# Splitting the expert weights during the first attention, and a new TensorE order in the first routing

## What was changed

The split moves into the first attention, in 64 chunks of 128x256. In step u ACT rounds chunk u-8 into one of four small buffers, POOL subtracts chunk u-11 in place (POOL's steps run up to two ahead), and ACT issues the store of chunk u-10's low part to DRAM and rounds that chunk of `w13` in place. The routing loads the low parts back with 8 DMAs. In the routing PE does the counts first, then both folds, and spreads keys and values evenly: one event after every third pair. The expert weights' softmax moves ahead in DVE and ACT. The bias of the values is no longer a matmul of one row for each value block: it is written once as row 77 of `v1`, and the second attention multiplies with 78 rows, its `prT` holding ones in that row.

```diff
 attention0_phase
+        low = [sb(f"low{i}", [P, CHUNK], F32R) for i in range(4)]
+        T_HIGH, T_LOW, T_ROUND = 8, 9 + LEAD, 10
+        def chunk_at(u, skew):
+            i = u.shift(-skew)
+            return i if i.within(CHUNKS) else None
+        def chunk(i):
+            return g.w13[:, bass.ds(i.n * CHUNK, CHUNK)]
...
+            for st in low_st:                                   # sync, at the end
+                sp.wait_ge(st, CHUNKS // 4 * 16)
...
+                i = chunk_at(u, T_LOW)                          # gpsimd
+                if i is not None:
+                    pool.wait_ge(w_high, i.n + 1)
+                    pool.tensor_tensor(low[i.mod(4)][:, :], chunk(i), low[i.mod(4)][:, :], ALU.subtract).then_inc(w_low, 1)
...
+                i = chunk_at(u, T_HIGH)                         # scalar, first in the step
+                if i is not None:
+                    if i.loop is None and i.off == 0:
+                        act.wait_ge(s_w13, E0 * 16)
+                    wait(act, low_st[i.mod(4)], i.div(4).n * 16)
+                    act.activation(low[i.mod(4)][:, :], chunk(i), ACT.Copy).then_inc(w_high, 1)
...
+                i = chunk_at(u, T_ROUND)                        # scalar, last in the step
+                if i is not None:
+                    act.wait_ge(w_low, i.n + 1)
+                    act.dma_start(g.w13_low_d[:, bass.ds(i.n * CHUNK, CHUNK)], low[i.mod(4)][:, :].bitcast(F32))\
+                        .then_inc(low_st[i.mod(4)], 16)
+                    act.activation(chunk(i).bitcast(F32R), chunk(i), ACT.Copy).then_inc(w_round, 1)
...
+CHUNKS = 64
+CHUNK = E0 * DC * 2 * M0 // CHUNKS
 Router.vector
+        weights(dve, link)
         dve.wait_ge(self.s_count, 1)
...
-        weights(dve, link)
         dve.wait_ge(self.s_pair, NT * K + 1)
 KeysValues.values
-            pe.matmul(out, g.ones[0:1, 0:LK], self.vb[0:1, :], start=True, stop=False)
             for c in range(DC):
...
-                                 start=False, stop=(c == DC - 1))
+                                 start=(c == 0), stop=(c == DC - 1))
-class Split:
...
 route0_phase
         def _(sp):
-            sp.wait_ge(kv.f_mm, kv.FOLDS)
+            n = E0 * DC * 2 * M0 // LOW                         # LOW = 8
+            for i in range(LOW):
+                sp.dma_start(g.w13_low[:, i * n:(i + 1) * n].bitcast(F32), g.w13_low_d[:, i * n:(i + 1) * n]).then_inc(s_low, 16)
+            sp.wait_ge(kv.f_out, kv.FOLDS)
+            sp.dma_start(g.v1[LK:LK + 1, :].rearrange("p (b d) -> p b d", d=D),
+                         kv.vb.unsqueeze(1).broadcast_to([1, NB, D])).then_inc(s_vb, 16)
...
+            sp.wait_ge(s_vb, 16)
+            sp.wait_ge(s_low, 16 * LOW)
...
         def _(act):
+            act.wait_ge(r.s_wdiff, 1)
+            act.activation(r.wexp[:, :], r.wsum[:, :], ACT.Exp).then_inc(r.s_wexp, 1)
             kv.folded(act)
             for event in range(kv.events):
-                split.scalar(act, event)
                 kv.scalar(act, event)
-            act.wait_ge(r.s_wdiff, 1)
-            act.activation(r.wexp[:, :], r.wsum[:, :], ACT.Exp).then_inc(r.s_wexp, 1)
...
-            split.gpsimd(pool)
...
         def _(pe):
             PAIRS = NT * K0
+            EACH = PAIRS // kv.events
+            r.tensor_counts(pe)
             kv.fold_keys(pe)
-            r.tensor_counts(pe)
             kv.fold_values(pe)
-            kv.keys(pe, 0, len(kv.pieces))
             r.tensor_table_open(pe)
             for i in range(PAIRS):
                 r.tensor_table(pe, At(None, 0, i))
-                if (i + 1) % (2 * PAIRS // NB) == 0:
-                    kv.values(pe, i // (2 * PAIRS // NB))
+                if (i + 1) % EACH == 0 and i // EACH < kv.events:
+                    n = i // EACH
+                    if n < len(kv.pieces):
+                        kv.keys(pe, n, n + 1)
+                    else:
+                        kv.values(pe, n - len(kv.pieces))
             r.tensor_table_close(pe)
 attention1_phase
-                    pe.matmul(ps_wo[p][:, 0:D], prT[p][0:LK, :], g.v1[0:LK, bass.ds(b.n * D, D)], start=False, stop=True)\
+                    pe.matmul(ps_wo[p][:, 0:D], prT[p][0:LK + 1, :], g.v1[0:LK + 1, bass.ds(b.n * D, D)],
+                              start=False, stop=True)\
```

More of the change, by code:

```diff
@@ L505, in attention0_phase @@
         ix = [sb(f"ix{i}", [P, 8], U32) for i in range(2)]
-        s_w, s_next = sem("s_w"), sem("s_next")
+        low = [sb(f"low{i}", [P, CHUNK], F32R) for i in range(4)]
+        s_w, s_next, s_w13, w_high, w_low, w_round = (sem(n) for n in (
+            "s_w", "s_next", "s_w13", "w_high", "w_low", "w_round"))
         s_x, x1_st, xn_st = ([sem(f"{n}{i}") for i in range(2)] for n in ("s_x", "x1_st", "xn_st"))
+        low_st = [sem(f"low_st{i}") for i in range(4)]
         v_ready = sem("v_ready")
@@ L545, in _ @@
             for e in range(E0):
-                sp.dma_start(g.w13[:, e * n:(e + 1) * n], g.ins["w13"][:, e * n:(e + 1) * n]).then_inc(s_next, 16)
+                sp.dma_start(g.w13[:, e * n:(e + 1) * n], g.ins["w13"][:, e * n:(e + 1) * n]).then_inc(s_w13, 16)
             def tile(s):
@@ L565, in _ @@
                 sp.wait_ge(xn_st[p], NT // 2 * 16)
-            sp.wait_ge(s_next, (12 + E0) * 16)
+            sp.wait_ge(s_next, 12 * 16)
+            for st in low_st:
+                sp.wait_ge(st, CHUNKS // 4 * 16)
         @block.gpsimd
@@ L1123, in route0_phase @@
         kv = KeysValues(nc, ctx, sem, g, g.bank[5:7], g.bank[7])
-        split = Split(sem, g.w13[:, :], g.w13_low[:, :], 16)
-        s_w2, s_beta = sem("w2"), sem("s_beta")
+        s_w2, s_beta, s_low, s_vb = (sem(n) for n in ("w2", "s_beta", "s_low", "s_vb"))
+        LOW = 8
         block = ctx.enter_context(nc.Block())
@@ L1156, in _ @@
         def _(act):
+            act.wait_ge(r.s_wdiff, 1)
+            act.activation(r.wexp[:, :], r.wsum[:, :], ACT.Exp).then_inc(r.s_wexp, 1)
             kv.folded(act)
             for event in range(kv.events):
-                split.scalar(act, event)
                 kv.scalar(act, event)
-            act.wait_ge(r.s_wdiff, 1)
-            act.activation(r.wexp[:, :], r.wsum[:, :], ACT.Exp).then_inc(r.s_wexp, 1)
-        @block.gpsimd
-        def _(pool):
-            split.gpsimd(pool)
         @block.tensor
@@ L1365, in attention1_phase @@
         x3, xm, xmT = ring("x3_", [P, D]), ring("xm", [P, D]), ring("xmT", [P, D])
-        s_w, s_next = sem("s_w"), sem("s_next")
+        s_w, s_next, pr_ones = sem("s_w"), sem("s_next"), sem("pr_ones")
         passed = [sem(f"passed_{n}") for n in ("dve", "pool", "act")]
@@ L1441, in _ @@
         def _(dve):
+            for i in range(2):
+                dve.memset(prT[i][:, :], 1.0).then_inc(pr_ones, 1)
             dve.wait_ge(s_w, 4 * 16)
@@ L1524, in step @@
                     wait(act, wo_mm, t.shift(-1).n)
+                    if t.loop is None and t.off < 2:
+                        act.wait_ge(pr_ones, t.off + 1)
                     act.activation(prT[p][0:LK, :], ps_t[0:LK, 0:P], ACT.Copy).then_inc(p_out, 1)
@@ L2096, in __init__ @@
         self.x1, self.x2, self.x3, self.xs = (scratch[n] for n in ("x1", "x2", "x3", "xs"))
-        self.xn, self.xn4, self.y0, self.y1, self.beta = (scratch[n] for n in ("xn", "xn4", "y0", "y1", "beta"))
+        self.xn, self.xn4, self.y0, self.y1, self.beta, self.w13_low_d = (
+            scratch[n] for n in ("xn", "xn4", "y0", "y1", "beta", "w13_low"))
 def program(nc, dram_in, out, scratch):
@@ L2220 @@
     out = nc.dram_tensor("out", (NTOK, D), F32, kind="ExternalOutput").ap()
+    low_d = nc.dram_tensor("t_w13_low", (P, E0 * DC * 2 * M0), F32, kind="Internal").ap()
     scratch = {n: nc.dram_tensor("t_" + n, s, F32, kind="Internal").ap() for n, s in (
         ("x1", (NTOK, D)), ("xn", (NTOK, D)), ("y0", (NS0 * P, D)), ("y1", (NS1 * P, D)), ("x2", (NTOK, D)), ("x3", (NTOK, D)), ("xn4", (NTOK, D)), ("xs", (NTOK, D)), ("beta", (1, NB * LK)))}
-    program(nc, dram_in, out, scratch)
+    program(nc, dram_in, out, dict(scratch, w13_low=low_d))
     res = run_bass_kernel_spmd(nc, [{"in_" + n: v for n, v in arrays.items()}], core_ids=[0])
```

## The computation

```python
# layer 0: 16-head attention, then top-2 of 8 experts
x = x + L0_xattn(layernorm(x), ctx, ctx, ...)
...
router_logits = x_flat @ moe_router                    # (4096, 8)
topk_logits, topk_idx = top_k(router_logits, 2)
topk_weights = softmax(topk_logits)
x_sort = x_flat[token_ids_sort]                        # tokens in order of expert
w13_out = ragged_dot(x_sort, moe_w13, group_sizes)     # moe_w13: (8, 256, 1024)
gate, up = split(w13_out, [512])
out_dispatch = ragged_dot(silu(gate) * up, moe_w2, group_sizes)
...
# layer 1: one attention over the same context
keys, values = ctx @ Wk.T + bk, ctx @ Wv.T + bv
attn = softmax(x @ Wq.T + bq, keys)
out = (x + attn @ values) @ Wo.T + bo
```

## The kernel as it stood

| | before |
|---|---|
| time, median of 3 | 1631.14 us |
| the profiled execution | 1630.64 us |
| span of its trace | 1628.8 us |
| PE / DVE / ACT / POOL busy, of the span | 86% / 52% / 32% / 40% |
| first attention | from about 117 to 382 us |
| first routing | from about 383 to 480 us |
| PE busy in 300 to 350 us, granted clock | 50.00 us, 1.00 |
| PE busy in 434 to 445 us, granted clock | 10.80 us, 0.50 |
| PE busy in 480 to 490 us, granted clock | 0.93 us, 0.50 |
| `w13` loaded (8 MB, start of the attention) | 415 to 437 GB/s while it ran |
| one issue of a DMA on SP in the attention | 0.33 to 0.38 us |

### Profiler output for the unedited kernel

How to read it: one execution, slowest core, us unless ns; L and a number is a source line. 1 busy time by engine, 2 the same in 40 slices (tenths; PEclk the granted TensorE clock), 3 DMA queues, 4 the chain that set the end, 5 groups by cost and what they waited for, 6 DMA issues and landing times. The chain is left out here.

```text
span 1628.8 us, 28769 instructions
## 1 busy us (share of the span) xinstructions
PE 1400.0 (86%) x7582; PEld 1059.2 (65%) x7583; DVE 850.3 (52%) x2251; ACT 523.3 (32%) x1082; POOL 650.4 (40%) x809
## 2 busy tenths in 40 slices
PE   7968999997779999999994677788699999979960
PEld 4646877774338888888883556634478888854540
DVE  5855888876832322332223677599723333325543
ACT  2544555554513222222221223221033333311100
POOL 1222444333512111111104666333265555517776
PEclk9988999997559999999997788789799999999985
DMA  2226111111003111111114834211165555755553
GB/s 85 65 63 259 59 50 48 58 54 48 26 6 104 52 52 52 49 51 48 52 39 162 265 121 127 84 62 36 48 229 164 159 163 160 140 127 168 163 151 116
DMA packets 106241, 161.43 MB, mean 99 GB/s; under 512 B 16067, under 2 KB 86340, under 8 KB 103878
## 3 DMA queue, kind: packets, MB, share of 16 engines
q1 hardware_dynamic: 81654, 92.84, 16.8%
q0 software_dynamic: 20352, 55.60, 13.1%
q10 hardware_dynamic: 4176, 12.27, 2.3%
HBM read 107.70 MB, written 52.96 MB: 99 GB/s over the span
## 5 line engine op out<-in xcount | busy, mean ns | idle before, releaser
L1860 POOL DMA_INDIRECT m_xg<-t_xn,token x160 | 151.4, 947 | 103.6 <-PE psum L1952 70.1
L1964 PE MATMUL psum<-gu,m_xT 128*128 x640 | 153.2, 383 | 0.0
L2024 POOL DMA_INDIRECT su_yg<-t_y,slot x128 | 124.3, 971 | 72.2 <-issue 34.1
L1216 POOL DMA_INDIRECT m_xg<-t_xn,token x54 | 51.3, 951 | 242.1 <-PE psum L1303 206.2
L1338 PE MATMUL psum<-w,m_hT 128*128 x576 | 136.3, 380 | 0.8 <-ACT m_hT L1257 0.8
L1276 DVE TENSOR_TENSOR m_h<-psum,m_h 128x512 f32<-128x512 f32 x72 | 49.8, 691 | 163.8 <-ACT m_h L1251 163.8
L1964 PEld LDWEIGHTS psum<-gu,m_xT 128*128 128x128 f32 x640 | 116.7, 192 | 12.8
L1317 PE MATMUL psum<-w,m_xT_high 128*128 x288 | 120.6, 419 | 0.0
L1923 DVE TENSOR_TENSOR m_h<-psum,m_sg 128x256 f32<-128x256 f32 x80 | 33.8, 423 | 160.4 <-ACT m_sg L1902 160.4
L1317 PE MATMUL psum<-w_low,m_xT_high 128*128 x288 | 114.2, 397 | 0.0
L1317 PE MATMUL psum<-w,m_xT_low 128*128 x288 | 114.0, 396 | 0.0
(11 more groups left out here) (277 smaller groups left out, 3079.3 us busy)
## 6 DMA issues: line engine op xcount, KB each, us to landing
t_y<-m_y SPq DMA_DIRECT2D x80, 256.0 KB, 2.2
w<-in_w SPq DMA_DIRECT2D x8, 1024.0 KB
t_x<-at_x SPq DMA_DIRECT2D x64, 128.0 KB, 1.9
gu<-in_gu ACTq DMA_DIRECT2D x8, 1024.0 KB
t_y<-top_v SPq DMA_DIRECT2D x36, 128.0 KB, 1.7
t_y<-top_i SPq DMA_DIRECT2D x36, 128.0 KB, 1.7
w<-in_x SPq DMA_DIRECT2D x16, 256.0 KB, 2.8
at_x_in<-in_x SPq DMA_DIRECT2D x32, 128.0 KB, 2.1
```

The source lines that it names most:

```text
L1860: pool.indirect_dma_start(out=xg[p][:, k * D:(k + 1) * D], out_offset=None, in_=g.xn4, in_offset=bass.IndirectOffsetOnAxis(ap=g.token[:, a ...
L1964: last = pe.matmul(ps_gu[p][:, k * 2 * M1:(k + 1) * 2 * M1], xT[p][:, at:at + P], g.gu[:, bass.ds(ex[k] * (DC * 2 * M1) + c * 2 * M1, 2 * ...
L2024: pool.indirect_dma_start(out=yg[p][k][:, :], out_offset=None, in_=g.y1, in_offset=bass.IndirectOffsetOnAxis(ap=g.slot[:, at:at + 1], axis ...
```

## Timing with the edit

Faster: a run takes 3.1% less time than it did.

| | before | after |
|---|---|---|
| time, median of 8 runs each | 1632.12 us | 1581.59 us (1578.53 to 1583.74) |
| ratio, 95% interval | | 0.9691 (0.9681 to 0.9702) |
| span of the profiled execution | 1628.8 us | 1579.8 us |
| last top-2 index copied on DVE (attention ends) | 382.00 us | 384.78 us |
| attention, from its first score matmul to that copy | 261.9 us | 262.6 us |

The seventh gather is the first one paced by steady expert work, so the last but one row holds the whole routing and its hand-over. It gives 51.7 us. The attention costs 0.7 us more. Together 51.7 - 0.7 - 2.1 = 48.9 us of the 49.0 us between the spans.

What follows compares the result with a forecast made beforehand. The prediction held that POOL's hold on DVE, then TensorE at half clock, bound the first routing, and that PE becomes the limit after the change. 1631 - 36 (routing) + 9 (attention) = 1604 us, range 1588 to 1621 us.

Steps and rivals of the forecast that it cites:

- Where VectorE's stall goes: First routing: some fifteen stalled DVE operations, 395 to 425 us, shrink to about 0.2 us each; pairs start near 395 us.
- the reload of the low parts: Routing: the 8 MB reload needs about 20 us at 420 GB/s and stays hidden.
- the second attention's extra row: Second attention: the extra row of its product costs nothing.
- Full clock for only part of the phase: First routing: PE ends between 433 and 461 us, taken as 443, instead of about 479: 36 us saved.
- the work said to take 37 us: TensorE after the folds: 12 key pieces at 1.30 us, eight value blocks at 2 us and tables, at full clock.
- The price in the attention: First attention: ACT's and POOL's added work just fits their idle time; charged 6 us plus 3 us, 9 us in all.
- the drain: End of the moved split, with its last stores: charged 3 us.
- the charge of 0.1 us a step: Attention steps of 3.86 us: two ACT copies, a DMA issue and POOL's hold on DVE, 6 us in all.
- The rival that would have made it slower: Attention: ACT overruns by 0.7 us a step, 45 us, routing gives back only 18: 1658 us; slower had chance 0.05.

## Looking back

### Why the prediction was right in direction and too small

The forecast was 1604 us with a range of 1588 to 1621 us; measured were 1581.59 us, a ratio of 0.9691 (0.9681 to 0.9702).

**The main cause.** Moving the expert weights' split out of the first routing gives nearly all of it. With that move alone, and TensorE's order, the bias matmuls and the softmax as before, the kernel took 1589.65 us, a ratio of 0.9715 (0.969 to 0.9741), and the routing shrank from 113.8 to 69.1 us. Of these 44.7 us two parts make 42.5; 1.8 us lie between the table and the first gather, and 0.4 us behind it.

- VectorE and TensorE no longer wait. POOL's subtractions of 2.3 us held VectorE's operations: a 128x64 shift took 2.40 us, now 0.19 us. The first value block starts 24.4 us after the attention's end instead of 44.8 us: 20.4 us. The Trainium skill, "SBUF — State Buffer", section "Who interferes with whom", states that GpSimd and some VectorE operations need the same ports and the later one waits for the whole of the other's instruction; the trace agrees, 2.1 to 2.4 us for operations that take 0.16 to 0.28 us alone.
- TensorE keeps its full clock. Before, it was starved while ACT and POOL did the split, its granted clock went from 1.00 to 0.50 (1.2 GHz), and from about 415 us it stayed there until after 490 us. Eight value blocks then took 6.71 us each instead of 3.95 us: 22.1 us. That this is the clock's history and not the loop itself was shown by putting a 7.64 us pause of TensorE ahead of the same loop: the kernel took 1620.13 us, and the routing 29.9 us more, 22 us of them not pause but half clock.

The fall in the kernel before, in busy times of three stretches of it (length, then busy time of PE, PEld, DVE, ACT and POOL with counts, then granted clock, DMA share, GB/s):

```profile
396.00:424.00 28.00, 15.78 (x44) 7.93 (x42) 27.83 (x14) 25.51 (x34) 28.00 (x13) 0.78 0.22 75
412.00:416.00 4.00, 2.23 (x6) 1.42 (x7) 4.00 (x3) 4.00 (x7) 4.00 (x3) 0.89 0.00 0
416.00:420.00 4.00, 1.89 (x6) 0.65 (x5) 4.00 (x3) 4.00 (x6) 4.00 (x2) 0.50 0.34 86
```

The clock had already been at 0.50 once, in 402 to 404 us, and came back while the keys ran; the fall at 415 us is the one that lasted.

The other parts of the change bring the remaining 7.0 us of the routing. They overlap with the split rather than add to it: all of the change without the moved split took 1609.19 us, and the kernel before with nothing but its bias matmuls removed took 1609.27 us, because value blocks without them bring a fallen clock back. In the changed kernel they are not optional, though: with only the bias matmuls put back it took 1610.89 us and 25.6 us more of routing, as the clock fell to 0.50 within the third value block without any long wait ahead of it. Putting TensorE's old order back into the changed kernel, without bias matmuls, cost 0.9 us of routing and nothing in the ratio.

**Where VectorE's stall goes: right.** The prediction had VectorE's some fifteen stalled operations at about 0.2 us each and its pairs from near 395 us; they ran at 0.16 to 0.28 us and the pairs began at 396.04 us, with the attention ending 2.8 us later than before. Right too were the reload of the low parts, which nothing waited for, and the second attention's extra row: from the seventh gather to the end the kernel took 1132.9 us against 1133.0.

**Full clock for only part of the phase: the step that failed.** The prediction gave TensorE's end as 433 us at full clock and 461 us at half, and took 443 us, "because busier PE should hold the full clock for part of it". The clock was 1.00 from 394 us to the end, and the table closed at 433.81 us. Measured from the attention's end that is 49.0 us instead of 97.6: 48.6 us against the 36 forecast, 12.6 us of the miss. 10 us of that are the step from 433 to 443 us; most of the rest is that the work said to take 37 us took 35.2. Mixing two clocks had no row behind it, and the reason given fails as well: PE held 1.00 while busy 7.66 of 10 us and had stayed at 0.50 while busy 5.00 of 5. In the runs the clock went with two other things: whether TensorE had been starved or paused before, and whether the value blocks had bias matmuls. The profile of before held two hints: from 408 to 412 us the keys ran at clock 1.00 with PE busy only 2.61 of 4 us, and the lasting fall came where PE was starved.

That the 37 us of work nearly came out is in part luck. The value blocks came 2.64 us apart and not 2, since each waited 0.58 us for ACT's copy of the one before, a wait that the sum left out; the tables, for which it had some 5 us, cost almost nothing beside the keys (1.21 us for a key piece with three tables).

**The hand-over: left out.** From the closing matmul to the first gather it took 2.3 us instead of 5.4 us. 1.5 us of the 3.1 are the softmax, which no longer stands behind the last value copy: VectorE's copy of the finished table (`token`) came 0.3 us after the closing matmul instead of 1.8 us, and 0.3 us also where the softmax was early but the split stayed in the routing. The other 1.7 us lie between that copy and the gather, 1.9 us instead of 3.6 us. They came with the moved split alone (1.9 us) and not in the two kernels that left it where it was (3.5 and 3.6 us); by what mechanism stays open.

**The price in the attention: over-sized.** The prediction charged 6 us for the steps and 3 us for the drain. Measured were 0.7 us in all (261.9 to 262.6 us), and about 1 us if the five kernels with the split in their attention are set against the three without (262.5 and 261.5 us on average). The single durations were about right: 0.40 and 0.42 us for the two copies and 0.34 us for the DMA issue, where it had 0.37, 0.37 and 0.35. Adding them up to 1.1 us was not: the issue ran beside the copy ahead of it, and the two copies overlap, so ACT's idle time before its `prT` copy fell by 0.72 us a step, from 1.54 to 0.82 us. And the charge of 0.1 us a step had no wait behind it. TensorE was busy 50.00 of 50 us before and after; ACT's idle time stayed above zero, so nothing reached TensorE. In the drain ACT's last added copy ended at 384.09 us, before the attention's last index copy at 384.78 us, and the first instruction of the routing came 1.5 us behind that one instead of 1.2 us. With 8.3 us of over-charge, 12.6 us of clock and work and 3.1 us of hand-over the forecast of a 27 us gain becomes 51 us, less 2.1 us by which the attention began later: 49 us, as between the traces (50.5 us between the medians).

**The rival that would have made it slower** (ACT's additions overrunning its idle time by 0.7 us a step) did not occur: 0.82 us a step were left.

### What to carry to other kernels

A step that starves TensorE can cost twice: the wait, and the half clock of what comes after it. Before pricing a stretch that is 97% busy, read its granted clock and look upstream for the stretch in which it fell; here a 7.64 us pause cost 29.9 us. Matmuls of one row can be folded into another product (here one more row of a 77-row operand, at no cost that the traces show), and of the value blocks only those without them brought a fallen clock back.

Added work on an engine with idle time in every step of a loop cost next to nothing here (0.7 us over 64 steps), while that idle time stayed above zero and the limiting engine stayed full. Charge it when the sum overruns, and see first which parts of it overlap: three durations that add up to 1.16 us took 0.72 us of idle time.

### What the runs showed of the hardware that was not expected

- The same sequence of instructions ran at either clock: 3.95 us a block at 1.00 through 24 us, and 6.71 us a block at 0.50 through 40 us with PE busy 38.79 us of them. The Trainium skill, "TensorE: Matmul & The Clock Gate", section "What's actually happening", states that the low clock is the default and that activity releases it. By the profile's busy share this trace disagrees: 97% busy did not release it, while blocks of the same product without one-row matmuls did, with PE busy 4.00 of 4 us and then 2.70 of 4 us as the clock rose. The busy share that the profile prints did not tell here which clock was granted.
- With bias matmuls and three table matmuls a block, the clock fell within the third block, with PE busy 6.83 of 8 us just before; with eight tables a block and the same period it held through all eight. Why stays open.
- POOL's subtraction ran beside the attention at 0.73 us a chunk. VectorE's 128x256 normalisation rose from a mean of 699 to 844 ns beside it, and the attention lengthened by 0.7 us.
- A DMA issue on ACT's queue (0.34 us) ran at the same time as the copy ahead of it on ACT, and the next copy started 0.39 us after that one, when it was done.
